# Row maxima computed one and a half pairs of heads ahead instead of two, in two attentions of a Trainium2 kernel

**Profile.** How to read it: one execution, slowest core, us unless ns; L and a number is a source line. 1 busy time by engine, 2 the same in 40 slices (tenths; PEclk the granted TensorE clock), 3 DMA queues, 4 the chain that set the end, 5 groups by cost and what they waited for, 6 DMA issues and landing times. The chain is left out here.

```text
span 1690.2 us, 37195 instructions
## 1 busy us (share of the span) xinstructions
PE 1459.6 (86%) x14376; PEld 600.2 (36%) x14376; DVE 1351.2 (80%) x2077; ACT 1152.6 (68%) x2334; POOL 319.6 (19%) x676
## 2 busy tenths in 40 slices
PE   3469999999999799999566999999999999997465
PEld 2235555555555444344221222222222222233332
DVE  3757888888888555674767999999999999966866
ACT  3417888888887434344232999999999999985243
POOL 4411222222222200010220112112211211220100
PEclk9759999999999699999865999999999999999777
DMA  4341111111121200000433101101111111101000
GB/s 99 107 118 31 39 40 39 38 37 38 55 58 29 56 1 1 1 1 14 68 62 45 25 25 34 27 25 30 31 25 27 40 45 37 29 8 52 25 0 25
DMA packets 103316, 62.91 MB, mean 37 GB/s; under 512 B 73408, under 2 KB 79632, under 8 KB 103152
## 3 DMA queue, kind: packets, MB, share of 16 engines
q1 hardware_dynamic: 91760, 52.73, 12.2%
q0 software_dynamic: 9808, 6.66, 2.0%
q10 hardware_dynamic: 1584, 1.26, 0.3%
HBM read 39.84 MB, written 19.92 MB: 35 GB/s over the span
## 5 line engine op out<-in xcount | busy, mean ns | idle before, releaser
L1032 DVE TENSOR_REDUCE negm<-wide 128x1 f32<-128x1024 f32 (+3 forms) x896 | 942.1, 1105 | 108.5 <-PE wide L1270 81.4
L717 ACT ACTIVATE Pr<-bank 128x512 f32<-128x512 f32 (+3 forms) x1792 | 893.7, 552 | 120.6 <-PE bank L1270 56.1
L1344 PE MATMUL bank<-Pr,Vop 128*32 128x256 f32 (+1 forms) x6912 | 549.6, 378 | 26.9 <-ACT cst L725 26.3
L1290 PE MATMUL wide<-Kop,Qop 48*128 48x512 bf16 (+3 forms) x1792 | 527.1, 374 | 45.4 <-DVE negm L1032 38.2
L1322 PE MATMUL bank<-Qop,Kop 51*128 51x512 bf16 (+3 forms) x1984 | 537.1, 344 | 13.2 <-issue 6.9
L1322 PEld LDWEIGHTS bank<-Qop,Kop 51*128 51x128 bf16 x1984 | 138.8, 93 | 337.0 <-ACT Pr L717 259.8
L1344 PEld LDWEIGHTS bank<-Pr,Vop 128*32 128x32 f32 x6912 | 142.6, 108 | 262.8 <-ACT Pr L717 122.4
L591 POOL DMA_DIRECT2D ctxT<-cst x256 | 139.6, 559 | 158.6 <-ACT cst L725 157.4
L1290 PEld LDWEIGHTS wide<-Kop,Qop 48*128 48x128 bf16 x1792 | 118.7, 94 | 90.5 <-DVE negm L1032 64.6
L561 POOL TENSOR_TENSOR mp<-negm,nought 128x16 bf16<-128x16 f32 x64 | 13.8, 215 | 722.9 <-DVE negm L1032 722.9
L1270 PE MATMUL bank<-corner,corner_eye 64*128 64x64 bf16 x1024 | 110.1, 191 | 0.0
(11 more groups left out here) (260 smaller groups left out, 1407.8 us busy)
## 6 DMA issues: line engine op xcount, KB each, us to landing
ctxT<-cst POOLq DMA_DIRECT2D x256, 18.0 KB, 2.1
scr_0q<-parts SPq DMA_DIRECT2D x4, 768.0 KB, 3.9
scr_0k<-parts SPq DMA_DIRECT2D x4, 768.0 KB, 5.3
Qop<-scr_0q SPq DMA_DIRECT2D x64, 48.0 KB
Kop<-scr_0k SPq DMA_DIRECT2D x64, 48.0 KB
parts<-ctxT SPq DMA_DIRECT2D x12, 256.0 KB, 3.4
parts<-rden SPq DMA_DIRECT2D x12, 256.0 KB, 3.6
scr_1q<-parts SPq DMA_DIRECT2D x64, 48.0 KB, 2.2
```

The lines of the kernel that those rows point to most:

```text
L717: act.activation(by_head(Pr[kt % 4])[:, a, c:c + n], at.bank[e][:, 0:n], ACT.Exp)\
L1032: dve.tensor_reduce(negm[u % 2][:, heads[0]:heads[-1] + 1, qt], src, AX.X, ALU.max, negate=True)\
L1290: last = pe.matmul(w[:, 0:m], Qop[u][rows, tok(qt)], Kop[u][rows, c:c + m], start=True, stop=not diag)
L1344: last = pe.matmul(pv[32 * k:32 * k + 32, lo * P:hi * P], Vop[u][:, kt, a, :], by_head(Pr[kt % 4])[:, a, c:c + (hi - lo) * P], start=kt == ...
```

**Starting point.**

| what | value |
| --- | --- |
| median of 3 runs | 1694.78 us (1694.73 to 1694.83) |
| the profiled execution's own time | 1692.04 us |
| its span in the trace | 1690.2 us |
| busy over the span: PE, DVE, ACT, POOL | 1459.6, 1351.2, 1152.6, 319.6 us |
| busy from 360 to 480 us (causal attention, 120 us): PE, DVE, ACT | 114.03, 99.38, 97.44 us |
| busy from 1200 to 1400 us (second attention, 200 us): PE, DVE, ACT | 196.15, 198.72, 194.10 us |

**Computes.**

```python
x = x + _layernorm(_L0_attn_ref(_layernorm(x), Wq, Wk, Wv, Wo))      # causal, 16 heads of 8
x = x + _layernorm(_L0_ffn_ref(_layernorm(x), ...))                  # router, 16 experts
x = x + _layernorm(_L1_attn_ref(_layernorm(x), W_qkv, ...))          # 16 heads, no mask
x = x + _layernorm(_L1_ffn_ref(_layernorm(x), ...))                  # 3 low-rank blocks
...
logits = jnp.einsum('bhqd,bhkd->bhqk', q, k) * scale
logits = jnp.where(causal_mask, neg, logits)                         # first attention only
attn = _softmax(logits, axis=-1)                                     # exp(logits - row maximum) / sum
out = jnp.einsum('bhqk,bhkd->bhqd', attn, v)
```

**Modification.** The maxima that stand beside the scores of a pair p are, for `kt` 0 to 3, the last four query tiles in the order of pair p + 1, and for `kt` 4 to 7 the first four of pair p + 2. Ahead of the first scores stand the maxima of pair 0 and four query tiles of pair 1. The order of the causal query tiles becomes 3, 2, 1, 0, 7, 6, 5, 4, so that each key tile has the same width of maxima beside it as before. The turned maxima of pair p + 1 stand behind `kt` 5 of pair p, where they stood behind `kt` 2 (`TURN`). Ahead of the loop, pair 0 is turned behind the second of the four tiles of pair 1. Two chunks of the output projection move from `kt` 0 and 1 of the last pair but one to `kt` 5 and 6. On GpSimd the store and the staging of values come before the splitting of maxima, and one transfer of reciprocals goes behind `add_branch`.

```diff
--- before.py
+++ after.py
@@ -241,14 +241,14 @@
 
         spA = Split("spA", RB)
 
-        TURN = 2
+        TURN = 5
         LOADS = 4 * len(QPARTS)
 
         class Attention:
             def __init__(s, name, causal, scr, ctxT, rden):
                 s.causal, s.scr, s.ctxT, s.rden = causal, scr, ctxT, rden
 
-                s.m_order = list(range(TB))[::-1 if causal else 1]
+                s.m_order = [(TB // 2 - 1 - k) % TB for k in range(TB)] if causal else list(range(TB))
 
 
                 s.steps, s.width = [], []
@@ -596,17 +596,18 @@
                 split_maxima(0, 0)
                 for p in range(PAIRS):
                     it, u = divmod(p, RING)
-                    if p + 1 < PAIRS:
-                        split_maxima(p + 1, (p + 1) % 2)
                     if p:
                         store(p - 1)
                         if p + RING - 1 < PAIRS:
                             stage(p + RING - 1)
+                    if p + 1 < PAIRS:
+                        split_maxima(p + 1, (p + 1) % 2)
                     if it and u == 1:
                         sums_in(it - 1)
-                    if it and u == 3:
+                    if it and u == 3 and p + 1 < PAIRS:
                         reciprocals_out(it - 1)
                 add_branch(pool, pj.norm, pj.added, 0)
+                reciprocals_out(PAIRS // RING - 2)
                 store(PAIRS - 1)
                 sums_in(PAIRS // RING - 1)
                 reciprocals_out(PAIRS // RING - 1)
@@ -1352,37 +1353,37 @@
                     for half in range(2):
                         scores(p, u, kt, 1 - a, half, last_pair)
                         if ahead is not None:
-                            maxima(*ahead, kt, a, half)
-
-                def pair(it, u, ahead, ahead_next, last):
-
-                    p = it * RING + u
-                    later = lambda n: (it + (u + n) // RING, (u + n) % RING)
-                    second = later(2) if ahead else None
-                    third = later(3) if ahead_next else None
+                            maxima(*ahead, (kt + TB // 2) % TB, a, half)
+
+                def pair(p):
+
+                    u, last = p % RING, p == PAIRS - 1
+                    beyond = lambda n: divmod(p + n, RING) if p + n < PAIRS else None
                     for kt in range(TB):
+                        side = beyond(1 if kt < TB // 2 else 2)
+                        if kt == TB // 2 and side is not None:
+                            s = at.loaded[side[1]]
+                            pe.wait_ge(s.handle, s.at(side[0], 16 * LOADS))
                         if kt:
-                            side_by_side(p, u, kt, 0, second, last)
+                            side_by_side(p, u, kt, 0, side, last)
                             weigh(p, u, kt - 1, 0)
                         elif p:
                             weigh(p - 1, (u - 1) % RING, TB - 1, 0)
-                        side_by_side(p, u, kt, 1, second, last)
+                        side_by_side(p, u, kt, 1, side, last)
                         if kt:
                             weigh(p, u, kt - 1, 1)
                         elif p:
                             weigh(p - 1, (u - 1) % RING, TB - 1, 1)
-                        if p == PAIRS - 2 and kt < 2:
-                            if kt == 0:
+                        if p == PAIRS - 2 and kt in (TB // 2 + 1, TB // 2 + 2):
+                            if kt == TB // 2 + 1:
                                 pe.wait_ge(at.mx_done.handle, at.mx_done.at(PAIRS - 1, at.n_units))
-                            project_out(pj, 0, w, range(2 * kt, 2 * kt + 2))
+                            c = 2 * (kt - TB // 2 - 1)
+                            project_out(pj, 0, w, range(c, c + 2))
                         if kt == TURN and not last:
                             turn_maxima(p + 1, (u + 1) % 2, at.exp_done.at(p, at.before[None] + 1))
-                    if third is not None:
-                        s = at.loaded[third[1]]
-                        pe.wait_ge(s.handle, s.at(third[0], 16 * LOADS))
                     if not last:
                         pe.wait_ge(at.mrow_ready.handle, at.mrow_ready.at(p + 1, 32))
-                        side_by_side(p + 1, (u + 1) % RING, 0, 0, third)
+                        side_by_side(p + 1, (u + 1) % RING, 0, 0, beyond(2))
                     else:
                         weigh(p, u, TB - 1, 0)
                         weigh(p, u, TB - 1, 1)
@@ -1390,18 +1391,18 @@
                 for u in range(2):
                     s = at.loaded[u]
                     pe.wait_ge(s.handle, s.at(0, 16 * LOADS))
-                    for k in range(TB):
+                    for k in range(TB if u == 0 else TB // 2):
                         for half in range(2):
                             for a in range(2):
                                 maxima(0, u, k, a, half)
                         if (u, k) in beside:
                             beside[u, k]()
-                turn_maxima(0, 0)
-                pe.wait_ge(at.loaded[2].handle, at.loaded[2].at(0, 16 * LOADS))
+                        if (u, k) == (1, 1):
+                            turn_maxima(0, 0)
                 pe.wait_ge(at.mrow_ready.handle, at.mrow_ready.at(0, 32))
-                side_by_side(0, 0, 0, 0, (0, 2))
+                side_by_side(0, 0, 0, 0, (0, 1))
                 for p in range(PAIRS):
-                    pair(p // RING, p % RING, p + 2 < PAIRS, p + 3 < PAIRS, p == PAIRS - 1)
+                    pair(p)
 
 
             with pe.Fori(0, ROUNDS) as it:
@@ -1438,8 +1439,8 @@
                 pe.wait_ge(ffn_t_copied.handle, 5)
 
             pe.wait_ge(a_evac.handle, a_evac.at(ROUNDS, 0))
-            attention(at1, pj1, W_O, {(0, TB - 1): turn_low_rank, (1, 1): lambda: merge_low_rank(0),
-                            (1, 3): lambda: merge_low_rank(1), (1, TB - 1): banks_read})
+            attention(at1, pj1, W_O, {(0, TB // 2 - 1): turn_low_rank, (0, TB // 2 + 1): lambda: merge_low_rank(0),
+                            (0, TB - 1): lambda: merge_low_rank(1), (1, 0): banks_read})
 
             pe.wait_ge(experts_in.handle, experts_in.at(3, 0))
             def logits(it, dst):
```

**Outcome.** The kernel now needs 2.5% more time.

The changed kernel took 1735.76 us (median of 4 runs, 1732.64 to 1743.92) against 1694.80 us before, a ratio of 1.0247 (95% interval 1.0216 to 1.0277). The profiled execution took 1732.64 us with a span of 1730.8 us, 40.6 us more than the 1690.2 us of before.

A forecast was written before the change was run, and what follows sets the result against it. TensorE was taken to set the pace of the causal pair loop (busy 114.03 of 120 us). The terms 60 - 10 - 9 - 3 + 6 = +44 us, 48 us with allowance, gave 1743 us, between 1718 and 1764.

The forecast's parts named there:

- The path: Turn to scores, ScalarE's copy and two DMAs: 3.91 us causal, 3.63 us second; 1.81 us of causal work left, second fits.
- The size of the wait: End of each of 31 causal pairs: TensorE waits 1.8 to 2.1 us, about 60 us.
- What comes back: Causal loop: 10 us taken off, since ScalarE catches up meanwhile and some small TensorE waits on it shrink.
- 60 - 10 = 50 us: Causal pair loop: about 60 us of TensorE waits, less 10 us as ScalarE catches up.
- The starts: Before the first scores: causal attention saves about 9 us, second at most 4.8 us, taken as 3 us.
- The ends: VectorE finishes last maxima half a pair closer to the end, its 3.46 us wait no longer covering: about 6 us back.
- The allowance: Second attention's narrow margin, a pair of 17.8 us with 4.4 us covering the turn: sum raised from +44 to 48 us.

**Why the prediction was right on the outcome, and where its steps missed.**

The main cause of the loss is the late turn in the causal attention: between the turned maxima and the scores that need them lie a copy and two DMAs, 3.39 us in the loop, and from the turn behind the sixth key tile on, the causal pair has only 2.0 us of work left. TensorE, which sets the pace, waits 1.42 us for each pair, and its clock falls behind every second wait: over 29 pairs 40.3 us of waiting and 10.0 us of lower clock. With only the turn moved and all else as before, the kernel took 1768.87 us; with the turn one key tile earlier in the changed kernel it took 1689.45 us against 1694.89 us before.

The prediction gave 1743 us (1718 to 1764), slower; 1735.76 us were measured. Point by point:

- **The path.** It said that the copy and DMAs behind the turn no longer fit into what is left of a causal pair, and that they fit in the second attention. Both hold: TensorE waited for these DMAs in 30 causal pairs, and with the change in the second attention alone the kernel took 1692.62 us, 2.3 us less than before. It gave 17.8 us for a pair there, where the trace has 18.45 us; that changes nothing in the argument.
- **The size of the wait.** It said 1.8 to 2.1 us at the end of each of 31 pairs, about 60 us, from the 3.63 and 3.91 us of this way at the start of the two attentions. In the loop the way took 3.39 us and the wait 1.42 us, and 30 pairs had one (at the last, part of the output projection fills it): about 42 us in all. The term was too large by 0.4 to 0.7 us a pair, for two reasons: the way is 0.24 to 0.52 us shorter in the loop than at the starts, and the turn itself covers 0.16 us more. Of the 0.52 us, 0.40 lie between the first DMA's issue and the scores, 121.80 - 118.57 = 3.23 us at the causal start before, against 312.18 - 309.35 = 2.83 us in the loop after; what makes them is not shown.

```profile
118.57 1.69 SPq L433 DMA_DIRECT2D Qop<-mst  x2
```

- **What comes back.** It took off 10 us because ScalarE would catch up in the wait. That step failed: pairs without a half-speed stretch grew by 15.00 - 13.61 = 1.39 us, nearly the whole wait of 1.42 us. What is held up behind the wait needs the scores first, and ScalarE's idle time in it gives nothing back: TensorE's longest wait for ScalarE in such a pair is the same 0.54 us before (first row) and after:

```profile
304.59 0.64 PE L1344 MATMUL bank<-Pr,Vop 128*32 128x256 f32 x8 [0.54 <-ACT cst L725]
...
300.35 0.64 PE L1345 MATMUL bank<-Pr,Vop 128*32 128x256 f32 x8 [0.54 <-ACT cst L726]
```

- **What was left out: the clock.** After every second wait TensorE fell to about half its clock for some 4 us (granted 0.56), which made every second pair 0.71 us longer. Five matmuls in each wait kept the granted clock at 1.00 and took 13.7 us off. So the 60 - 10 = 50 us forecast for the loop met the 50.3 us measured over 29 pairs by luck, through misses that cancel: 29 x 1.39 = 40.3 us of waiting and 10.0 us of lower clock. The Trainium skill, page "TensorE: Matmul & The Clock Gate", section "HAM oscillation — how this bites in real kernels", tells of a kernel whose TensorE waited for a DMA in each turn of its loop, 3 to 5 us long, and fell to half clock again and again. This trace agrees as to the pattern, with shorter waits: 1.42 us of standing still in each pair, and 0.56 granted behind every second one.
- **The starts.** It said that the first scores come 9 us sooner in the causal attention and 3 us sooner, from its first maxima, in the second; 10.0 and 4.1 us were measured. The 10.0 us are good to about 2 us, as the first turn of the old start lies between 116.39 and 118.68 us in the three traces that have it. That the second attention's start is held by the stores of parts was right: the turn is done 17.9 us before the first scores (940.48 and 958.37), and the last store is issued at 953.34 us.
- **The ends.** It said 6 us back over both attentions, as VectorE finishes its last maxima closer to the end. By the two traces it was 2.4 us behind the causal attention and nothing behind the second. From the first scores of the last causal pair to VectorE's first maxima of the second attention it took 319.3 us before and 321.7 us after (550.16 to 869.48 and 590.82 to 912.55). The step's mechanism is there: VectorE's 3.46 us of waiting are gone, and TensorE now waits 4.38 us for VectorE's layer norm, where it went straight on before (first row below). Against that, TensorE's products of the last causal pair took 14.0 us instead of 19.3 us (granted 1.00 and 0.55 over most of them). Behind the second attention, from its last products with the values to the end, it took 174.3 us before and 174.2 us after. The +1.6 us from its first scores on lie in its loop.

```profile
569.39 1.97 PE L1234 MATMUL wide<-ident,xn 128*128 128x128 f32 x16
...
609.17 4.10 PE L1235 MATMUL wide<-ident,xn 128*128 128x128 f32 x16 [4.38 <-DVE xn L961]
```

- **The allowance** of 4 us for the second attention's narrow margin was used in part: six of its pairs took 18.73 instead of 18.45 us, 6 x 0.28 = 1.7 us, and the others kept their 18.45 us.

**What to carry to other kernels.**

When a value goes through other engines and a DMA before the pacing engine needs it, measure that way from issue to use in the loop itself, and place the start so that the work left behind it is longer; here one narrow key tile (about 1.1 us) decided between 41 us lost and 5 us won. In a masked attention the work per step shrinks, so a place that is safe in the full attention need not be safe in the causal one. Price a repeated short stop of TensorE at more than its own length, as the clock may follow; when the order of the work can't be changed, throw-away matmuls in the stop win that part back.

**What the runs showed of the hardware.**

Waits of 1.4 to 1.5 us, once in about 15 us, were enough to bring TensorE's granted clock down to about half (0.51 to 0.57 in the stretches behind them, close to the lower of its two levels, 1.2 GHz), though it was back at work at full clock for about 1.1 us first. The changed kernel had this behind every second wait, for some 4 us; with the late turn alone, at the same length of wait, it came behind 18 of 29 waits instead of 14 and lasted up to 6.9 us (mean granted clock from 200 to 500 us 0.88 against 0.95). What makes that difference is open. With the wait shortened to about 0.2 us, or filled with matmuls, the clock stayed at 1.00.

The two DMAs that write the maxima's rows took 312.18 - 309.35 = 2.83 us from the first issue to the first scores. SyncE issues them one after the other (1.56 us for both); the second row is the second of them alone:

```profile
309.35 1.56 SPq L433 DMA_DIRECT2D Qop<-mst  x2
...
310.17 0.74 SPq L433 DMA_DIRECT2D Qop<-mst  x1
```

The Trainium skill's page "SBUF — State Buffer", section "The DMA setup-cost knee (why "@ 1 MiB" ≠ asymptote)", gives about 2 us as the fixed cost of one transfer, most of it completion. The trace agrees: from the second issue to the scores it is 312.18 - 310.17 = 2.01 us, for a transfer of 6 KB.
